# Block masks of five attention groups: copied into PSUM by ScalarE in place of TensorE's mask products

### What does this kernel compute?

```python
Q = (x @ Wq + bq).reshape(B, N, N_HEAD, Q_DIM).transpose(0, 2, 1, 3)
K = (x @ Wk + bk).reshape(B, N, N_HEAD, Q_DIM).transpose(0, 2, 1, 3)
V = (x @ Wv + bv).reshape(B, N, N_HEAD, V_DIM).transpose(0, 2, 1, 3)
scores = jnp.einsum('bhid,bhjd->bhij', Q, K)
...
attn = jax.nn.softmax(columns, axis=-1)
out = attn @ V
out = out.transpose(0, 2, 1, 3).reshape(B, N, N_HEAD * V_DIM)
return out @ Wo + bo
```

### What does the change do?

For groups 3 to 7 the two mask products are left out. ScalarE copies a constant mask of 111 x 111 fp32, repeated for the four heads of a bank, into each of the two score banks of group g, right behind the exponentials of group g - 2, which are the last readers of those banks; the copy of group g is thus in ScalarE's list between the exponentials of g - 2 and of g - 1. TensorE's scores of such a group wait for the mask in place of the exponentials, and are added to it. Groups 1, 2 and 8 to 10 keep their mask products. The mask is loaded with the other constants, whose second transfer becomes 112 columns wider.

```diff
+        other_images = const_sb[0:W3, C_MASK:C_MASK + W3].unsqueeze(1).to_broadcast([W3, 4, W3])
...
+        MASK_WRITTEN = [3, 4, 5, 6, 7]
...
+            def write_mask(g):
+                if g in MASK_WRITTEN:
+                    act.wait_ge(exp_ready, 8 * (g - 1))
+                    for b in range(2):
+                        act.activation(score_bank(g, b)[0:W3, 0:4 * W3].rearrange("p (j n) -> p j n", j=4), other_images,
+                                       ACT.Copy).then_inc(mask_ready, 1)
...
                 exps(step, 1)
+                write_mask(step + 2)
...
                 for b, rows in enumerate(both):
-                    if g >= 2:
+                    if g in MASK_WRITTEN:
+                        pe.wait_ge(mask_ready, 2 * MASK_WRITTEN.index(g) + b + 1)
+                    elif g >= 2:
                         pe.wait_ge(exp_ready, 8 * (g - 2) + 4 * (b + 1))
-                    if masked:
+                    if masked and g not in MASK_WRITTEN:
                         mm(score_bank(g, b)[0:n, 0:4 * W3], maskL[rows, :], maskR[rows, :, :].rearrange("p j n -> p (j n)"),
                            start=True, stop=False)
...
+        c[mine, C_MASK:C_MASK + W3] = -BIG
+        c[mine, C_MASK:C_MASK + W3][:, mine] = 0.0
```

More of the change, by code:

```diff
@@ L38 @@
 RB_ROWS = 65
-C_ID, C_EPS, C_TRI, C_ONE, C_SLOT, C_EXP, C_ML, C_MR, C_TOK, C_SPARE, C_END = 0, 128, 136, 264, 392, 488, 496, 608, 720, 730, 736
+C_ID, C_EPS, C_TRI, C_ONE, C_SLOT, C_EXP, C_ML, C_MR, C_TOK, C_SPARE, C_MASK, C_END = 0, 128, 136, 264, 392, 488, 496, 608, 720, 730, 736, 848
 ROWS = 96
@@ L199, in build @@
         out_set, y_added = sems("out_set y_added")
+        mask_ready = sem("mask_ready")
         v_grouped, wT_hi_ready, wT_lo_ready, split_hi_ready, split_lo0_ready, split_lo_ready = sems(
@@ L1123, in scores @@
                         last = mm(score_bank(g, b)[0:n, j * W3:j * W3 + n], qT_sb[rows, 4 * o + j, s:s + n],
-                                  kT_sb[rows, 4 * o + j, s:s + n], start=not masked, stop=j == 3 or not masked)
+                                  kT_sb[rows, 4 * o + j, s:s + n], start=not masked, stop=j == 3 or not masked,
+                                  skip_group_check=g in MASK_WRITTEN)
                         if j == 3:
```

### What did one profiled run look like?

The page is one execution under the profiler, slowest core; times in us unless marked ns, Lnnn a source line. Parts: engine busy times, 40 slices in busy tenths (PEclk is TensorE's granted clock), DMA queues, the critical chain, the costliest instruction groups (busy, mean ns, idle before and its releaser), DMA issues.

```text
span 182.3 us, 4150 instructions
## 1 busy us (share of the span) xinstructions
PE 172.9 (95%) x1525; PEld 157.6 (86%) x1525; DVE 119.6 (66%) x280; ACT 109.9 (60%) x379; POOL 86.3 (47%) x81
## 2 busy tenths in 40 slices
PE   7999999999999999999999999989999999999960
PEld 2799877999988888887989899879899999999960
DVE  0856674891358777789856789889648665665620
ACT  3166793365586766668949343785855865766600
POOL 1058979695032333346541054204508458298633
PEclk9999999999999999999999999999999999999998
DMA  5999956746700000029310069999039999222212
GB/s 161 376 410 412 368 158 168 187 93 210 252 4 0 0 4 0 5 36 390 101 75 36 0 185 296 353 384 302 2 66 387 268 311 374 49 22 25 22 22 22
DMA packets 17601, 29.78 MB, mean 163 GB/s; under 512 B 1730, under 2 KB 13186, under 8 KB 17489
## 3 DMA queue, kind: packets, MB, share of 16 engines
q1 hardware_dynamic: 16270, 27.82, 46.2%
q0 software_dynamic: 896, 0.79, 3.5%
q10 hardware_dynamic: 416, 0.92, 1.5%
HBM read 25.70 MB, written 1.39 MB: 149 GB/s over the span
## 4 chain that ended last, share of the span: by engine, by line
PE 68%; DVE 10%; ACT 9%; DMA 5%; issue 3%; SPq 1%; POOLq 1%; POOL 1%; DVEq 0%; ACTq 0%
PE bank L1326 16%; PE bank L1070 12%; PE bank L1342 11%; PE bank L1172 8%; ACT e_sb L532 6%; PE bank L1044 5%; PE bank L1152 4%; DMA patches_sb<-patches 4%; PE bank L1135 3%; PE bank L1211 3%; PE bank L1123 2%; DMA out<-y_sb,row_at 2%; DVE ln_sb L670 1%; DVE neg_max L726 1%; DVE eT_sb L736 1%
## 5 line engine op out<-in xcount | busy, mean ns | idle before, releaser
L532 ACT ACTIVATE e_sb<-bank,neg_max 111x111 f32<-111x111 f32 (+1 forms) x96 | 31.7, 360 | 12.5 <-DVE neg_max L726 12.5
L385 POOL TENSOR_TENSOR e_sb<-e_sb,row_inv 111x444 f32<-111x444 f32 (+1 forms) x24 | 20.1, 844 | 34.9 <-DVE row_inv L745 34.9
L1326 PE MATMUL bank<-xe_sb,w 128*128 128x93 f32 x256 | 29.7, 275 | 0.4 <-DVE xe_sb L916 0.4
L1326 PEld LDWEIGHTS bank<-xe_sb,w 128*128 128x128 f32 x256 | 29.1, 192 | 0.8 <-issue 0.7
L417 POOL TENSOR_TENSOR w_lo<-w,w_hi 128x1024 fp32r<-128x1024 f32 x8 | 21.6, 2702 | 9.8 <-ACT w_hi L595 9.8
L427 POOL DMA_INDIRECT out<-y_sb,row_at x8 | 12.9, 1606 | 20.9 <-DMA out<-y_sb,row_at 11.2
L595 ACT ACTIVATE w_hi<-w 128x1024 fp32r<-128x1024 f32 x16 | 16.1, 1051 | 9.9 <-PE bank L1342 9.9
L532 ACT ACTIVATION_READ_ACCUMULATOR e_sb<-bank,neg_max 111x1 f32 (+1 forms) x96 | 21.4, 223 | 0.0
L1070 PE MATMUL bank<-lnT_hi,w_hi 128*128 128x296 f32 x64 | 20.7, 324 | 0.2 <-DVE kT_sb L759 0.2
L633 ACT ACTIVATE bank<-bank,b_sb 128x93 f32<-128x93 f32 x64 | 15.8, 316 | 6.1 <-PE bank L1326 6.1
L1070 PE MATMUL bank<-lnT_hi,wqk_lo 128*128 128x296 f32 x64 | 19.1, 299 | 0.0
(11 more groups left out here) (153 smaller groups left out, 433.9 us busy)
## 6 DMA issues: line engine op xcount, KB each, us to landing
w<-w SPq DMA_DIRECT2D x16, 1024.0 KB, 7.4
patches_sb<-patches SPq DMA_DIRECT2D x3, 384.0 KB, 6.6
w_raw<-wv SPq DMA_DIRECT2D x1, 1024.0 KB, 9.3
w_raw<-wq SPq DMA_DIRECT2D x1, 1024.0 KB, 12.0
w_raw<-wk SPq DMA_DIRECT2D x1, 1024.0 KB, 15.1
wo_sb<-wo SPq DMA_DIRECT2D x1, 1024.0 KB, 17.5
wT_sb<-wT ACTq DMA_DIRECT2D x2, 384.0 KB, 5.0
patches_sb<-patches SPq DMA_DIRECT2D x4, 192.0 KB, 5.5
```

The lines of the kernel that those rows point to most:

```text
L385: pool.tensor_tensor(e, e, row_inv[0:n, g % 2, b, :].unsqueeze(2).to_broadcast([n, 4, n]), ALU.mult).then_inc(norm_ready, 1)
L532: act.activation(e_sb[0:n, g % 2, b, j, 0:n], score_bank(g, b)[0:n, j * W3:j * W3 + n], ACT.Exp, bias=neg_max[0:n, g % 2, b, j:j + 1], acc ...
L1326: last = mm(bank[UP_BANKS[q]][:, k * CAP:(k + 1) * CAP], w1_sb[e][:, c, hc * 128:(hc + 1) * 128], xe_sb[:, c, e, :], start=c == 0, stop=c ...
```

### How long did it take before?

| what | before |
|---|---|
| time, median of 3 | 184.14 us (183.93 to 184.62) |
| profiled execution | 184.11 us, span 182.3 us |
| PE (TensorE matmul) busy | 172.9 us, 95% of the span |
| DVE (VectorE) busy | 119.6 us, 66% |
| ACT (ScalarE) busy | 109.9 us, 60% |
| POOL (GpSimd) busy | 86.3 us, 47% |
| granted TensorE clock | 0.997 of full speed |
| attention, step 0 to step 11 (first scores) | 48.0 to 93.9 us of the span |

### Did it help?

The edit hardly moved the run time (-0.42%).

The kernel with the change took 183.5 us (median of 13 runs, 182.95 to 184.1), the kernel before 184.29 us (183.86 to 184.62, 13 runs beside them). The ratio is 0.9958, with a 95% interval of 0.9946 to 0.997: faster, by about 0.8 us. That lies inside the range, and is some 0.6 of the 1.3 us that was forecast.

The account below looks back on a forecast made before the run. TensorE was taken to set the pace where the change acts: five pairs at 0.33 us free 1.65 us, of which four, 1.3 us, arrive. So 184.1 - 1.3 = 182.8 us, between 182.2 and 183.8.

Parts of the forecast that it names:

- 0.33 us for a pair, 1.65 us for five: TensorE in attention: a group's pair of mask products takes 0.33 us, so five groups without it free 1.65 us.
- The copies fit ScalarE's gaps: ScalarE behind a group's last exponentials: two copies, 0.85 to 0.95 us a group, fit idle gaps of 1.13 and 1.88 us.
- The way to 186.9 us: Rival: gaps shrink, copies push the exponentials, each of five steps loses about 0.55 us net; slower had chance 0.06.
- Four of five savings arrive, and the fifth only lengthens the wait for GpSimd: TensorE's 0.31 us wait at 86.2 us: exponentials gain only from four earlier masks, 1.3 us; the wait grows by the fifth.
- After attention everything shifts: Behind the GpSimd wait TensorE is bound again; expert products wait 0.4 us in all, so 1.3 us should reach the end.

### Why was the prediction right in direction and too large in size?

**The main cause.** The change leaves out TensorE's pair of mask products in each of five groups, and ScalarE copies the mask into PSUM instead. A pair held TensorE for 0.23 us before the first score product, and without the pair the 16 score products take 0.96 us in place of 0.87 us. The block goes from 1.10 to 0.96 us, so a group gives 0.14 us by these starts and the step is 0.13 us shorter (4.83 to 4.70 us); five groups give 0.65 to 0.7 us. The trace has 0.69 us less between the first scores and the experts, and the timed runs 0.8 us. It is TensorE's own price, and nothing that ScalarE's masks take back: with the masks of the five groups left out altogether the kernel took 183.51 us and its score products the same 0.96 us, against 183.5 us with ScalarE's copies. The outcome that was held likeliest, faster by over 0.5%, with a chance of 0.70, is not the one measured: 0.42%, with an interval of 0.30 to 0.54%, falls to "within 0.5%", which had 0.24.

**The step that was mis-sized: 0.33 us for a pair, 1.65 us for five.** The number was the length of the pair's piece in the chain of waits. As such pieces follow one another, it was taken for what a pair costs and so for what would go. A piece there runs from the end of the instruction before to its own end. The mask product's modelled length is 0.39 us, the score product's 0.26 us, so the mask piece is longer, and the piece of the scores behind it shorter (0.78 us), than their starts are apart (0.23 and 0.87 us). With the pair gone, 0.18 us came back in the piece of the scores: 0.09 us of bookkeeping and 0.09 us that the scores really take longer. With a second pair added to the kernel before, a pair cost 0.18 us from start to start, all five 0.97 us on the way to the experts, and the timed runs rose by 1.17 us. The Trainium skill, in "Perfetto Trace Analysis", section "Tensor Engine Instruction (MATMUL, LD_WEIGHTS)", says that the profiler estimates a matmul's end and does not observe it. The trace of before agrees in that the pair's modelled end, 63.47 us, lies 0.17 us behind the start of the scores, 63.30 us; starts were the safer reading here.

**The copies fit ScalarE's gaps: right.** A pair of copies took 1.01 us, a little above the 0.85 to 0.95 us that was reckoned; the shortest of ScalarE's idle times that had to take a pair of copies, 1.13 us, was used up and the exponentials behind it were not late. With the copies kept and the products put back, the kernel took 184.12 us against 184.21 us before, so the copies cost nothing that these runs can show. The way to 186.9 us, by copies that push the exponentials, did not come about.

**Four of five savings arrive, and the fifth only lengthens the wait for GpSimd: wrong, though it cost little.** Late in attention TensorE waits 0.31 us for rows that GpSimd scales. That wait stayed at 0.31 us, and 0.66 us, all five savings, had arrived there. The rows waited for are the first half of group 8, and group 7 is the last that the change touches. Group 7's exponentials had gained four (79.70 to 79.65 us, 0.51 us with the 0.46 us of the later entry), as forecast, but group 8's had gained five (83.48 to 83.28 us, 0.66 us): they wait for maxima of scores behind the fifth saving, and ScalarE had 0.55 us of idle time ahead of them to give up, of which 0.41 us was left. With 0.33 us a pair and this step corrected, the forecast would have been further off, at 1.65 us; the two errors leaned to opposite sides. That the time lies in the range is in part this luck, and in part the width of the range.

**After attention everything shifts: right.** The experts waited 0.4 us in all in both kernels.

**What the 0.09 us is.** It is not the wait for the mask: with that wait moved ahead of the transposes the scores still took 0.96 us. It is not the copied mask: without any mask they took 0.96 us too. A small pair of 64 columns in front brought them to 0.94 us only, the full pair to 0.87 us. It lies in the first products of the block: the third score product starts 0.10 us behind the first before (63.40 and 63.30 us), and 0.19 us behind it with the change (63.60 and 63.41 us). The starts of the weight loads go along with it: with the full pair the first score weights start to load 0.18 us ahead of the first score product, with the small pair 0.03 us, with none 0.01 us or less. Such a beginning is not peculiar to scores and masks: in the trace of before eight transposes take 0.87 us behind a projection, where their weights start to load 0.14 us ahead of them (62.06 and 62.20 us), and 0.97 us behind the products with V, where load and product both start at 80.59 us. That the load is the cause is argued from these starts; no run has changed the load alone. The Trainium skill, in "TensorE: Matmul & The Clock Gate", section "Step-by-step: what each phase is for", says that TensorE may pull a weight load ahead of matmuls in flight where row groups don't conflict or the load goes to a background buffer. The trace of before agrees, with a load at 63.12 us under products that began at 63.07 us. Why the load is not pulled under the transposes, which stand ahead of the scores in the kernel with the change, stays open.

### What carries over to other kernels?

Price a matmul that is to go by the distance from its start to the start of what follows, and then ask what the follower will look like as the first of its block: here the pair's 0.23 us came down to 0.14 us, as the score products behind it took 0.09 us longer. A weight load of the follower, hidden by the leading product, would explain that, but this is argued and not shown. A piece of the chain of waits is the right place to look, but its length, 0.33 us here, depends on modelled ends; the sum over the whole block, without the product, is what counts. Work moved into an engine's idle gap was free here, where the gap stood ahead of a wait for another engine (184.12 us with the copies added, 184.21 us without); leaving that work out altogether is the run that shows it (183.51 us, against 183.5 us).

### What did the runs show of the hardware?

- Two bf16 products of 444 columns, in different halves of the rows and in different banks, cost 0.18 to 0.19 us together inside a block, in the trace with a second pair added.
- Ahead of attention the seven kernels do the same work, but for the wider constants of five of them, and yet they enter it at 48.01 to 48.12 us in five traces and at 48.40 and 48.47 us in two. The two late ones load the wider constants, but so do three of the others; the cause stays open. A single pair of spans could have missed a gain of 0.7 us.
- Score products added to a mask that ScalarE wrote into PSUM ran no slower than products that start fresh: 0.96 us for 16 in both.
